# Order of side work in the attention loop: one row of four steps instead of two rows of two

### What is the reference?

```python
xn = layernorm(x)
# attention: 16 heads of 64, low-rank q and kv (512), rope, no mask
h = layernorm(xn) * ln_scale + ln_bias
q, k, v = heads((h @ w_down_q.T) @ w_up_q.T), heads((h @ w_down_kv.T) @ w_up_k.T), heads((h @ w_down_kv.T) @ w_up_v.T)
s = softmax(rope(q) @ rope(k).T / 8) @ v @ w_out.T + xn
# gate: router picks the top 511 tokens by weight; rmsnorm, masked attention, gelu feed-forward on them
proc = (x1 + gelu(rmsnorm(x1) @ w1) @ w2) * weight
g = silu(proc at the chosen tokens, xn elsewhere)
out = x + s * g
```

### What does the change do?

TensorE's order within one round of four scores. Side step numbers and their content stay the same, and so do VectorE's and ScalarE's programs.

Before: S(i+1), values 0, S(i+2), side i+1 and i+2, S(i+3), values 1, S(i+4), side i+3 and i+4.
After: S(i+1), values 0, S(i+2), values 1, S(i+3), side i+1 to i+4, S(i+4).

```diff
@@ -748,16 +748,13 @@
             if q:
                 tensor_av(e, q - 1, 0)
             tensor_scores(e, i + 2)
-            side.step(i + 1)
-            side.step(i + 2)
-            tensor_scores(e, i + 3)
             if q:
                 tensor_av(e, q - 1, 1)
+            tensor_scores(e, i + 3)
+            for k in range(i + 1, min(i + 5, NS)):
+                side.step(k)
             if i + 4 < NS:
                 tensor_scores(e, i + 4)
-                side.step(i + 3)
-                side.step(i + 4)
-        side.step(NS - 1)
         tensor_av(e, NS // 4 - 1, 0)
         tensor_av(e, NS // 4 - 1, 1)
         side.finish()
```

### Where does the old version spend its time?

How to read it: one execution, slowest core, us unless ns; L and a number is a source line. 1 busy time by engine, 2 the same in 40 slices (tenths; PEclk the granted TensorE clock), 3 DMA queues, 4 the chain that set the end, 5 groups by cost and what they waited for, 6 DMA issues and landing times.

```text
span 1701.2 us, 30864 instructions; the slowest of 8 cores (1680.2 to 1701.2 us)
## 1 busy us (share of the span) xinstructions
PE 1359.4 (80%) x9715; PEld 559.5 (33%) x9715; DVE 1015.0 (60%) x1965; ACT 1230.7 (72%) x1348; POOL 139.2 (8%) x162
## 2 busy tenths in 40 slices
PE   0787767965668778887578888899899999868997
PEld 0343322322224322342133333343334333323332
DVE  2677488636555467757586546654845576372345
ACT  2677676865657777888578967887778878789881
POOL 3111000030011100000000200001101010020000
PEclk9999998978888899999799999999999999989998
DMA  9433521253989422214222253235325340114566
GB/s 194 144 100 106 65 60 32 63 112 84 146 156 164 88 41 54 63 41 68 69 54 54 92 83 54 32 35 69 38 38 63 44 54 4 53 51 148 165 195 228
DMA packets 193546, 144.78 MB, mean 85 GB/s; under 512 B 139885, under 2 KB 165485, under 8 KB 191954
## 3 DMA queue, kind: packets, MB, share of 16 engines
q0 software_dynamic: 76640, 51.02, 20.7%
q1 hardware_dynamic: 101152, 82.72, 17.7%
q10 hardware_dynamic: 15600, 9.08, 2.0%
HBM read 136.76 MB, written 46.79 MB: 108 GB/s over the span
## 4 chain that ended last, share of the span: by engine, by line
PE 43%; DVE 23%; issue 12%; ACT 10%; DMA 8%; SPq 2%; ACTq 1%; another core or an unknown queue 1%; DVEq 1%
PE PS L776 8%; PE PA L798 7%; ACT pt L1535 7%; PE PB L798 7%; PE PG L675 3%; PE PG L469 3%; PE PG L660 3%; DMA a_scr<-bx 3%; PE PG L441 3%; DVE r_q L824 2%; PE PS L721 2%; PE PG L420 2%; DVE FA L1169 2%; SPq L1589 1%; DVE r_s L826 1%
## 5 line engine op out<-in xcount | busy, mean ns | idle before, releaser
L1535 ACT ACTIVATE pt<-PS 128x1024 bf16<-128x1024 f32 x1024 | 1019.0, 1025 | 297.6 <-PE PS L776 270.6
L798 PE MATMUL PA<-pt,vt 64*128 64x512 bf16 x2048 | 551.7, 391 | 61.8 <-DVE osb L875 57.8
L798 PE MATMUL PB<-pt,vt 64*128 64x512 bf16 x2048 | 552.3, 392 | 0.9 <-remote 0.7
L776 PE MATMUL PS<-qt,kt 64*128 64x512 bf16 x2048 | 413.9, 394 | 104.6 <-ACT pt L1535 97.6
L798 PEld LDWEIGHTS PA<-pt,vt 64*128 64x128 bf16 x2048 | 193.5, 97 | 161.5 <-issue 84.0
L776 PEld LDWEIGHTS PS<-qt,kt 64*128 64x128 bf16 x2048 | 110.6, 95 | 360.5 <-issue 303.3
L798 PEld LDWEIGHTS PB<-pt,vt 64*128 64x128 bf16 x2048 | 192.2, 97 | 90.2 <-issue 15.0
L824 DVE CAST r_q<-PG 128x512 bf16<-128x512 f32 x112 | 76.8, 686 | 95.2 <-PE PG L420 61.5
L420 PE MATMUL PG<-ckv,wk 128*128 128x512 bf16 x256 | 76.5, 401 | 12.9 <-DVE r_q L824 5.4
L441 PE MATMUL PG<-wv,ckv 128*128 128x128 bf16 x1024 | 75.9, 224 | 7.7 <-DVE vt L851 6.0
L699 PE MATMUL PS<-idbf,FA 128*128 128x128 bf16 x256 | 22.7, 241 | 73.0 <-ACT FA L1499 73.0
(11 more groups left out here) (242 smaller groups left out, 1634.3 us busy)
## 6 DMA issues: line engine op xcount, KB each, us to landing
FA<-x SPq DMA_DIRECT2D x32, 512.0 KB, 3.8
bx<-x SPq DMA_DIRECT2D x32, 256.0 KB
sg_scr<-osb SPq DMA_DIRECT2D x32, 256.0 KB, 2.4
a_scr<-bx SPq DMA_DIRECT2D x32, 256.0 KB, 2.9
mt_scr<-FA SPq DMA_DIRECT2D x32, 256.0 KB, 9.6
FA<-fw POOLq DMA_DIRECT2D x32, 256.0 KB, 4.7
FA<-fw POOLq DMA_DIRECT2D x8, 1024.0 KB, 8.4
FA<-sg_scr SPq DMA_DIRECT2D x16, 512.0 KB, 5.8
```

Source lines behind the costliest of these rows:

```text
L776: m = e.matmul(sb_[:, h * 512:(h + 1) * 512], kt[64 * h:64 * h + 64, p % 2, kc * 128:(kc + 1) * 128], qt[64 * h:64 * h + 64, p % 2, qb * 5 ...
L798: m = e.matmul(PB if h else PA, vt[r, p % 2, k, 64 * h:64 * h + 128], pt[r, k % RING, h * 512:(h + 1) * 512], start=(k + cross == 0), stop ...
L1535: e.activation(pt[:, i % RING, :], s_bank(i), AF.Exp, scale=0.125).then_inc(sem["a_ex"], 1)
```

### What were the times without the change?

| | |
|---|---|
| time, median of 3 runs | 1699.96 us (1698.27 to 1717.16) |
| profiled execution | 1702.83 us, span 1701.2 us, cores 1680.2 to 1701.2 us |
| TensorE matmuls busy | 1359.4 us (80%) |
| ScalarE busy | 1230.7 us (72%), of it exponentials of scores 1019.0 us (1024 x 1025 ns) |
| VectorE busy | 1015.0 us (60%) |
| ScalarE waits for a score (PE PS L776) | 270.6 us, 336 times |
| a score waits for an exponential (ACT pt L1535) | 97.6 us, 123 times |
| value phase waits for VectorE's copy (DVE osb L875) | 57.8 us, 26 times |
| chain that ended last | PE 43%, DVE 23%, issue 12%, ACT 10%, DMA 8% |
| granted TensorE clock, whole span | 0.94 to 0.95 of full speed on all cores |

### Faster or slower?

The edit cost 3.9% of the run time.

The changed kernel took 1773.84 us (median of 4 runs) where the kernel before took 1708.56 us (median of 4), run beside it. The ratio is 1.0386, with a 95% interval of 1.0259 to 1.0512: 3.9% slower, some 65 us. The profiled execution took 1767.76 us, its slowest core 1766.2 us, with a mean granted clock of 0.940 (0.943 before).

A forecast was written before the change was run, and what follows sets the result against it. Both engines were taken as nearly full in the dense stretch, with TensorE waiting for nothing. The sum was 1700 + 17 + 10 = 1727 us, VectorE's 5 us held against low-clock rounds; range 1685 to 1765 us.

The forecast's parts named there:

- Saved at the changes between 64-row and 128-row matmuls: On TensorE's path, four changes between scores and side matmuls a round become two, saving 0.2 us a round.
- The wait of 0.4 us in a dense round: After a long side row, the third score's exponential path takes 1.7 us against 1.3 us of work; TensorE waits 0.4 us.
- 17 us for about 90 dense rounds and 10 us on the rest: Net loss, wait less saving: 0.2 us in each dense round gives 17 us; another 10 us put on the other rounds.
- Less loss where side work is thin: In rounds with thin side work ScalarE sets the pace, so less than the dense round's 0.2 us is lost.
- 5 us for VectorE's freeing of the third turn's bank: Three short attention turns of side work in one row wait for VectorE to free a bank, estimated at 5 us.
- Rounds at the low clock, where longer value phases cover the wait: In low-clock rounds longer value phases hide the wait and the saving stands; held against the 5 us for VectorE.
- The strongest other way: New 0.4 us falls into TensorE's existing waits, 0.2 us saved in 256 rounds stays: about 1655 us; over 2% faster: 0.13.

### Why was the prediction wrong: the third score's wait and its price held, a second wait was left out?

The prediction said 1727 us, slower by 27, with up to 1765; it came to 1773.84 us, slower by about 65 than the kernel before beside it. In a round of the changed kernel TensorE does the first score (right behind the side row), the second score, a value phase, the third score, a value phase, the fourth score and the side row. A score may start only when the exponential of the score two before it has ended. The sums below are those of core 3's loop, which became 60.5 us longer.

**The main cause.** Scores waited 96 us longer for exponentials, and the fewer changes between 64-row and 128-row matmuls gave back only 41 us. 65 of the 96 us are the third score's (73 us instead of 8): from the first score to the third TensorE has 1.3 us of work (two scores and one value phase), while the first score's exponential lets the third one start only after 1.71 us. 29 us are the second score's (53 instead of 24), in rounds with little side work. With the exponentials cut to half of their columns in both orders, the third score's wait fell to 3 us, and the new order was 1.9% slower than the old one and not 3.9%. With one side step moved between the second and the third score, the third score's wait fell to 13 us, and the kernel came from 3.9% to 1.7% behind. With the four steps in two rows again, value phases left together, it fell to 5 us and the second score's to 30, and the kernel came to 1.2% behind.

**Saved at the changes between 64-row and 128-row matmuls: right.** The prediction gave 0.2 us a round, two changes of 0.10 us; the changes fell from 871 to 462, which is 41 us, or 0.16 us a round, since some rounds have no row to begin with. The Trainium skill says in "TensorEngine Tiling (Array Packing)", section "Key Properties", that a change of tiling mode drains the engine; the trace fits that so far as each change costs time (0.31 us between starts where 0.21 is usual), but does not show what the engine does meanwhile.

**The wait of 0.4 us in a dense round: right.** 0.54 us to the exponential, 1.03 for it and 0.15 back were put at 1.7 us; the trace shows 1.71 (1292.24 to 1293.95), a wait of 0.41, and a round with ten side matmuls at 5.38 us instead of 5.17.

**17 us for about 90 dense rounds and 10 us on the rest: near for this wait, though not by the count.** In the 83 rounds of the stretch that was read as dense, third scores waited 28 us longer and the changes cost 15 us less: 13 us. In the other 173 rounds it was 37 and 26 us: 11 us. So the third score's wait and the saving leave 24 us together, where 27 were forecast. The number of rounds was not right: 155 waited by 0.3 to 0.6 us, 63 us together, 90 of them outside the dense stretch. I had taken a busy share of TensorE of 0.7 to 0.8 there to mean light rounds, but that share is an average. Before the change the median round of the whole loop took 5.18 us with 1.7 us of side matmuls; 38 rounds of over 6.5 us, 375 us together, held the long waits that pull the share down. That each of these further rounds also has its saving is what kept the net small.

The Trainium skill says in "Perfetto Trace Analysis", section "Identifying the Most-Contended Engine", that the busy share of matmuls is not a good measure of how close TensorE is to its roofline. The trace bears that out: it draws a matmul 0.38 us long where the next one can follow after 0.21, and so printed only 0.24 of a wait of 0.41 us.

**Less loss where side work is thin: wrong, and this is the step that failed.** The prediction looked at one wait only, the third score's, and took rounds with little side work to lose less. It had no term for the second score. In those rounds the fourth, the first and the second score stand together, and the second waits for the fourth one's exponential with nothing to do: a median of 0.97 us in the 21 rounds in which the fourth and the first score start under 0.8 us apart, and 29 us more than before over all rounds, 26 of them outside the dense stretch. That is most of what is missing between 24 us and the loop's 60.5. The other 7 us are a sum of small differences, most of it within the value phases, where low-clock stretches fell differently; whether the new order causes that is not shown. Another 4.5 us lie outside the loop.

**5 us for VectorE's freeing of the third turn's bank: not there.** Side matmuls waited 103 us after, 109 before; the closer turns in a row did not make them wait longer in all.

**Rounds at the low clock, where longer value phases cover the wait: right.** Where the value matmuls ahead of the third score follow each other by 0.4 us instead of 0.21 (a granted clock of 0.5), it came 0.40 us behind them in the median of 128 rounds over all eight cores, so without a wait; at the full clock it came after 0.62 us. These are 22 of 255 rounds on core 3, so they held off some 9 us of waiting at most (an estimate, 22 times 0.41; not all of them have a long row).

**The strongest other way (1655 us, the wait falls into idle time that exists): wrong.** The existing idle time was in few, long waits, and a short wait in most rounds can't fall into those.

### What carries over to other kernels?

With two buffers between two engines, look at the order of one round and not at the sum of its work: for each item that needs a buffer back, add up the work between it and the item two before, and compare it with the whole hand-over (here 1.7 us). Do so for the full round and for the empty one, since gathering the filler in one place made both of them wait here, at different items (the third score in full rounds, the second in empty ones). And read the rounds from the starts of their items, not from the busy share of a stretch: a few long waits can make a stretch of dense rounds look idle.

### What did the runs show that I had not expected?

- With the value phases together, the second one, which accumulates into the same two banks and waits for the first by a semaphore, starts 0.32 us after the score between them instead of 0.21: 0.1 us in each round, some 22 us more in the loop than before, as soon as only one score lies between the phases and that score itself is not late.
- An exponential of 512 columns took 0.60 us and one of 1024 took 1.02, so half of the columns save only two fifths of the time. Back to back they start 0.49 and 0.90 us apart, so in a row they save nearly half.
- With exponentials of half the columns the two-row kernel gained only 2.4%, although ScalarE was busy for 417 us less (1230.7 to 814.2): the median round took 5.2 us with either, so in most rounds TensorE sets the pace.
